# The residual of a feed-forward block: fp32 product with the identity, or a transposition that opens the accumulation

## The chip, the cores and the metric

The kernel runs on one core of a Trainium2 chip. TensorE multiplies, VectorE, ScalarE and GpSimd do the elementwise work, SyncE issues most of the DMAs. The metric is the device time of one execution in microseconds (us).

## The reference

x has shape (32, 256, 256): 32 batches of 256 nodes with 256 features. One adjacency matrix (256, 256) serves all of them. Four graph layers follow one another, each with a residual and a layer norm. What the change touches is in the first:

```
out = elu(gat_heads(h, adj, W_out, a_out))          # h: output of four attention heads
ffn = relu(out @ w1 + b1) @ w2 + b2
y   = ffn + out                                     # this residual
x   = layernorm(x + layernorm(y) * gamma + beta)
...
x   = layernorm(x + gnn(x, adj, W, b))              # layer 2
x   = layernorm(x + attention(x, adj, ...))         # layer 3, 8 heads of 32
x   = layernorm(x + gnn(x, adj, W, b))              # layer 4
```

All is computed and compared in fp32.

## The kernel before

A batch is 256 x 256, held as two tiles of 128 partitions. The work on a batch is cut into some hundred steps, and each engine has its own list of steps for an iteration (the functions `iteration` of each engine's block). An entry `on(i, s, step, ...)` runs the step for batch i - s, so five batches are in flight: iteration i starts batch i and does the feed-forward block of batch i - 1, layer 2 of batch i - 2, the attention of batch i - 3. The order within a list is written out by hand and each engine goes strictly through its own; semaphores join them. Each of the 8 PSUM banks holds a fixed rotation of results (`BANKS`); a step waits until its bank was read (`vacant`) and its inputs are there.

Most products are done in three passes over operands split in a high and a low part (`product3`, L1199, type fp32r). The transpositions (`transposes`, L1216) and some smaller products are done on plain fp32 operands, the feed-forward block among them.

The feed-forward block keeps `out` turned: `out2_t` has features on the partitions and nodes along the row. `feed_forward_1` (L1309) makes the hidden layer, turned as well; ScalarE applies the bias and relu and writes it to `hid` (L641, the tensor is `p2`, so rows call it `p`). `feed_forward_2` makes y with nodes on the partitions, in four parts of 128 x 128: for part (t, c) two products of `hid` with w2 (L1321), and a third with `out2_t` as the stationary operand and the identity as the moving one (L1323). This third product turns `out` back and adds it to the part in one go. The four parts lie side by side in one bank. VectorE then adds b2 (`feed_forward_sum`, L969) and takes the statistics of the norm.

TensorE's list around it: `turn_1` (head 1), `feed_forward_1`, `project_1` (1, 0), `feed_forward_2`, `turn_x3`, `project_1` (1, 1), `scores` 0, `attend_1` 0, `turn_1` 2, `own_and_messages_3` 0, `attend_1` 1, `own_and_messages_3` 1, `turn_1` 3; and at the head of the next iteration `attend_1` 2, `turn_3` 0, `project_v`, `turn_3` 1, `attend_1` 3, `turn_x1`. VectorE's norms are L958, its copies of the low part of turned tensors L871, its masked logits L889.

Of the kernel before, what the change touches and what calls it, by code (L numbers as in the profile page):

```python
# [114 lines left out]
def wait(eng, sem_value):  # L115
    sem, value, *bank = sem_value
    if value > 0 and not (bank and bank[0] in IMPLIED[eng.engine]):
        eng.wait_ge(sem, value)


def build(nc, x, xt, adj, adjt, w_heads, w_heads_t, w_out, w_out_t, a_columns, w1, w2, l1_wt, wq_t, wk_t, wv_t, wo_t,
# [7 lines left out]
    K = D // P  # L129
# [4 lines left out]
    with ExitStack() as ctx:  # L134
        def sb(name, shape, dt=F32):
            return ctx.enter_context(nc.sbuf_tensor(name, shape, dt))
# [18 lines left out]
        w1_s, w2_s, wo_s = sb("w1_s", [P, K, D]), sb("w2_s", [P, K, D]), sb("wo_s", [P, K, D])  # L155
        ident = sb("ident_s", [P, P])
# [29 lines left out]
        hid = p2  # L186
        low2, nmax2 = sb("low2", [P, T]), sb("nmax2", [P, T])
        sum2, inv2 = sb("sum2", [P, T]), sb("inv2", [P, T])
        out2_t = sb("out2_t", [P, K, N])
# [981 lines left out]
        def _(pe):  # L1171
# [34 lines left out]
            def rows_cut(t):  # L1206
                return slice(t * P, (t + 1) * P)
# [105 lines left out]
            def feed_forward_2(b):  # L1313

                wait(pe, banks.was_read("hid", b))
                wait(pe, banks.vacant("y", b))
                for t in range(T):
                    for c in range(K):
                        part = banks.half("y")[:, t, rows_cut(c)]
                        for k in range(K):  # L1320
                            nc.tensor.matmul(part, hid[:, k, rows_cut(t)], w2_s[:, k, rows_cut(c)],  # L1321
                                             start=(k == 0), stop=False)
                        ins = nc.tensor.matmul(part, out2_t[:, c, rows_cut(t)], ident[:], start=False, stop=True)  # L1323
                ins.then_inc(banks.filled("y", b)[0], 1)

            def own_and_messages(b, tile, t, rows_h, rows_l, turned, w_h, w_l):
# [107 lines left out]
            def iteration(i):  # L1434
# [37 lines left out]
                on(i, 1, feed_forward_1)  # L1472
                on(i, 0, project_1, 1, 0)
                on(i, 1, feed_forward_2)
                on(i, 3, turn_x3)
                on(i, 0, project_1, 1, 1)
# [59 lines left out]
```

## Time and profile before

| | |
|---|---|
| median of 3 runs | 1723.23 us (1717.67 to 1723.38) |
| the profiled execution's own time | 1715.24 us |
| its span, first to last instruction | 1713.3 us |
| TensorE busy, matmul | 1642.0 us (96%), 13184 instructions |
| ScalarE busy | 1373.1 us (80%) |
| VectorE busy | 1332.8 us (78%) |
| GpSimd busy | 1004.6 us (59%) |
| granted TensorE clock, mean | 0.987 |

The profiled execution took 8 us less than the median; the span leaves out 1.9 us of it. Busy time of a matmul counts from its start to its modelled end, and several are in the pipeline at once, so the distance from one start to the next is the price of a matmul, and not the duration in its row. Filling and emptying the row of batches take some 110 us at the start and 80 at the end; the rest is one pattern that repeats.

### The profile page before, as it was taken

To read this page: it belongs to the slowest core of one execution; us is meant where nothing else is said; L and a number is where in the kernel's file an instruction comes from. 1 tells how busy PE (TensorE), PEld (TensorE's weight loads), DVE (VectorE), ACT (ScalarE), POOL (GpSimd) and SP (SyncE) were. 2 spreads that over 40 slices of the span, in tenths; PEclk is the share of its full clock that TensorE was granted. 3 is DMA by queue.
4 is the path that set the end of the run, shared out by engine and by line. 5 is a ranking of instruction groups with operands and counts; after the bars stand their busy time and mean duration, and the time that the engine had idled before them with its cause. 6 is when DMAs were issued, how large, how long until landed. Compare 5 with 4: busy or idle time off the path is not lost.

```text
span 1713.3 us, 37727 instructions
## 1 busy us (share of the span) xinstructions
PE 1642.0 (96%) x13184; PEld 1443.3 (84%) x13184; DVE 1332.8 (78%) x4502; ACT 1373.1 (80%) x3755; POOL 1004.6 (59%) x937
## 2 busy tenths in 40 slices
PE   6789999999999999999999999999999999999985
PEld 5678898888889888889888888988888888888864
DVE  4467888877888887878888788888777888878774
ACT  4568888888888888888888888888888888888753
POOL 1356666555666555666655566665566665556643
PEclk9899999999999999999999999999999999999998
DMA  6000000000000000000000000000000000000000
GB/s 214 7 7 14 14 20 20 20 14 14 20 14 20 20 20 13 14 14 20 20 20 14 14 20 14 20 20 20 14 14 17 16 20 20 20 8 19 8 13 13
DMA packets 34348, 35.91 MB, mean 21 GB/s; under 512 B 2416, under 2 KB 33520, under 8 KB 34160
## 3 DMA queue, kind: packets, MB, share of 16 engines
q1 hardware_dynamic: 32416, 31.93, 6.1%
q8 instruction: 105, 1.72, 0.4%
q10 hardware_dynamic: 1744, 1.58, 0.3%
q14 instruction: 83, 0.68, 0.1%
HBM read 25.12 MB, written 8.39 MB: 20 GB/s over the span
## 4 chain that ended last, share of the span: by engine, by line
PE 79%; ACT 11%; DVE 5%; issue 3%; POOL 2%; DMA 1%; ACTq 0%; POOLq 0%; DVEq 0%
PE bank L1199 47%; PE bank L1216 12%; PE bank L1340 3%; PE bank L1321 3%; PE bank L1403 3%; PE bank L1376 3%; PE bank L1309 3%; DVE x L958 3%; ACT p L561 2%; ACT pt L602 2%; ACT g_key L543 2%; PE bank L1323 2%; ACT p L557 1%; ACT g_query L544 1%; ACT var_eps L509 1%
## 5 line engine op out<-in xcount | busy, mean ns | idle before, releaser
L375 POOL TENSOR_TENSOR p<-p,inv 128x512 f32<-128x512 f32 x416 | 444.2, 1068 | 358.1 <-DVE inv L923 356.0
L561 ACT ACTIVATE p<-p,nmax 128x256 f32<-128x256 f32 x832 | 414.0, 501 | 64.0 <-DVE nmax L889 56.0
L1216 PE MATMUL bank<-ident_s,p 128*128 128x128 f32 x1664 | 251.7, 278 | 8.9 <-POOL p L375 5.4
L1216 PEld LDWEIGHTS bank<-ident_s,p 128*128 128x128 f32 x1664 | 194.7, 142 | 41.5 <-POOL p L375 22.4
L889 DVE CUSTOM_DVE_ANT_0 p<-bank,att_mask 128x256 f32<-128x256 f32 x512 | 191.8, 416 | 21.5 <-PE bank L1216 14.7
L958 DVE TENSOR_SCALAR x<-x,mean_var,rstd 128x256 f32<-128x256 f32 x320 | 186.0, 623 | 28.8 <-POOL rstd L390 26.9
L390 POOL TENSOR_TENSOR rstd<-var_eps,minus_half 128x2 f32<-128x2 f32 x160 | 112.3, 702 | 153.5 <-ACT var_eps L509 153.5
L409 POOL TENSOR_TENSOR heads_l<-elu,heads_h 128x512 fp32r<-128x512 f32 x128 | 167.7, 1311 | 17.9 <-ACT heads_h L620 12.8
L889 DVE CUSTOM_DVE_ANT_0 p<-bank,gat_mask 128x256 f32<-128x256 f32 x320 | 122.4, 419 | 68.8 <-PE bank L1242 37.8
L1199 PE MATMUL bank<-pt_h,feats_h 128*128 128x256 f32 x512 | 153.1, 299 | 5.4 <-DVE pt_l L871 5.4
L561 ACT ACTIVATION_READ_ACCUMULATOR p<-p,nmax 128x1 f32 x832 | 158.2, 190 | 0.0
L1199 PE MATMUL bank<-wout_h,heads_h 128*128 128x258 f32 x512 | 148.1, 289 | 4.7 <-POOL heads_l L409 4.7
L602 ACT ACTIVATE pt<-bank 128x512 f32<-128x512 f32 x256 | 147.5, 577 | 4.5 <-PE bank L1216 4.5
L1199 PE MATMUL bank<-wout_l,heads_h 128*128 128x258 f32 x512 | 145.3, 284 | 0.0
L1199 PE MATMUL bank<-wout_h,heads_l 128*128 128x258 f32 x512 | 145.2, 284 | 0.0
L1199 PE MATMUL bank<-pt_h,feats_l 128*128 128x256 f32 x512 | 144.7, 283 | 0.0
L1199 PE MATMUL bank<-pt_l,feats_h 128*128 128x256 f32 x512 | 144.4, 282 | 0.0
L923 DVE RECIPROCAL inv<-sum 128x2 f32<-128x2 f32 x416 | 66.3, 159 | 75.2 <-ACT p L561 73.8
L948 DVE BATCH_NORM_STATS2 stats<-x 128x6 f32<-128x256 f32 x320 | 118.3, 410 | 2.7 <-POOL x L405 1.5
L1199 PE MATMUL bank<-wh_h,xt_h 128*128 128x512 f32 x256 | 118.3, 462 | 0.2 <-DVE wout_l L829 0.2
L1199 PEld LDWEIGHTS bank<-pt_h,feats_h 128*128 128x128 f32 x512 | 97.3, 190 | 12.0 <-DVE pt_l L871 6.4
L1199 PE MATMUL bank<-wh_h,xt_l 128*128 128x512 f32 x256 | 103.6, 405 | 0.0
(167 smaller groups left out, 5300.1 us busy)
## 6 DMA issues: line engine op xcount, KB each, us to landing
xt_l_given<-in_xt_dram SPq DMA_DIRECT2D x32, 256.0 KB, 2.7
x_s<-in_x_dram SPq DMA_DIRECT2D x32, 256.0 KB, 2.7
out_dram<-x SPq DMA_DIRECT2D x32, 256.0 KB, 2.2
wout_l_given<-in_w_out_dram SPq DMA_DIRECT2D x2, 512.0 KB, 8.7
l_l_given<-in_l_wt_dram SPq DMA_DIRECT2D x4, 256.0 KB, 8.2
rows<-in_row_vectors_dram SPq DMA_DIRECT2D x1, 640.0 KB, 9.1
wh_l_given<-in_w_heads_dram ACTq DMA_DIRECT2D x2, 256.0 KB, 4.6
wh_l_given<-in_w_heads_dram SPq DMA_DIRECT2D x2, 256.0 KB, 4.2
```

Of the source, the lines that this page charges most:

```text
L375: nc.gpsimd.tensor_tensor(probs, probs, spread(inv), ALU.mult).then_inc(done, 1)
L390: nc.gpsimd.tensor_tensor(rstd[:, i], var_eps[:, i], minus_half[:], ALU.pow).then_inc(rstd_ready[i], 1)
L409: nc.gpsimd.tensor_tensor(heads_l[:, 2 * h:2 * h + 2], elu1[:, h % 2], heads_h[:, 2 * h:2 * h + 2].bitcast(F32), ALU.subtract).then_inc(he ...
L561: last = nc.scalar.activation(probs[:, t], probs[:, t], ACT.Exp, bias=nmax[:, t:t + 1], scale=scale, accum_out=sums[:, t:t + 1])
L602: nc.scalar.activation(pt3[:, h % PT3], banks.half(f"t3_{h}"), ACT.Copy)\
L889: last = nc.vector.tensor_tensor_reduce(e[:, t], banks.half(tile)[:, t], mask[:, t], 1.0, 3e38, ALU.add, ALU.min, low[:, t:t + 1])
L923: nc.vector.reciprocal(inv, sums).then_inc(ready, 1)
L948: last = nc.vector.bn_stats(stats[:, i, t], src[:, t])
L958: last = nc.vector.tensor_scalar(buf[:, t], buf[:, t], mean_var[:, i, t, 0:1], rstd[:, i, t:t + 1], ALU.subtract, ALU.mult)
L1199: ins = nc.tensor.matmul(out_ap, a(k), c(k), start=(n == 0), stop=(n == 3 * tiles - 1))
L1216: ins = nc.tensor.transpose(banks.half(tile)[:, k, rows_cut(t)], src[:, t, rows_cut(k)], ident[:])
L1309: ins = nc.tensor.matmul(banks.half("hid")[:, m], w1_s[:, k, rows_cut(m)], out2_t[:, k], start=(k == 0), stop=(k == K - 1))
```

## The change

In each of the four parts of y, the residual comes first in place of last, and it comes as a transposition (`is_transpose=True`) of the same `out2_t` tile, with the same identity. It opens the accumulation (`start=True`), and the two products with w2 are added to it. The semaphore that tells of the full bank is incremented by the last product of w2 now.

```diff
                 for t in range(T):
                     for c in range(K):
                         part = banks.half("y")[:, t, rows_cut(c)]
+                        nc.tensor.matmul(part, out2_t[:, c, rows_cut(t)], ident[:], start=True, stop=False, is_transpose=True)
                         for k in range(K):
-                            nc.tensor.matmul(part, hid[:, k, rows_cut(t)], w2_s[:, k, rows_cut(c)],
-                                             start=(k == 0), stop=False)
-                        ins = nc.tensor.matmul(part, out2_t[:, c, rows_cut(t)], ident[:], start=False, stop=True)
+                            ins = nc.tensor.matmul(part, hid[:, k, rows_cut(t)], w2_s[:, k, rows_cut(c)],
+                                                   start=False, stop=(k == K - 1))
                 ins.then_inc(banks.filled("y", b)[0], 1)
```

TensorE's order at this step, in an iteration of the full pattern, with the two semaphores that it waits for (read5: y's bank was read; read1: the hidden layer was taken from its bank and written). Rows with - are before, with + after; `w_s` is w2, `p` the hidden layer, `out_t` the residual:

```order
-L1321 MATMUL bank<-w_s,p 128x128 [waits read5,read1]
-L1321 MATMUL bank<-w_s,p 128x128
-L1323 MATMUL bank<-ident_s,out_t 128x128
-L1321 MATMUL bank<-w_s,p 128x128 x2
-L1323 MATMUL bank<-ident_s,out_t 128x128
...
+L1320 MATMUL bank<-ident_s,out_t 128x128 [waits read5,read1]
+L1322 MATMUL bank<-w_s,p 128x128 x2
+L1320 MATMUL bank<-ident_s,out_t 128x128
+L1322 MATMUL bank<-w_s,p 128x128 x2
...
 L1216 MATMUL bank<-ident_s,x 128x128 [waits x3_ready]
 L1216 MATMUL bank<-ident_s,x 128x128 x3
```

In each part the product with the identity has moved ahead of the two with w2, the waits stand ahead of the first instruction as before, and what follows (the transpositions of x3) is unchanged. The lists of the other engines are the same in both.

## Rows read from the trace of the kernel before

**Rows 1.** The page's first part: busy time, share, instructions of each engine.
```profile
PE 1642.0 (96%) x13184; PEld 1443.3 (84%) x13184; DVE 1332.8 (78%) x4502; ACT 1373.1 (80%) x3755; POOL 1004.6 (59%) x937
```

**Rows 2.** Busy time of PE, PEld, DVE, ACT, POOL in one stretch; clock, DMA share, GB/s.
```profile
112.00:1635.00 1523.00, 1508.01 (x12308) 1332.86 (x12306) 1233.65 (x4193) 1274.13 (x3509) 935.18 (x868) 1.00 0.06 17
```

**Rows 3.** The page's chain that ended last, by line.
```profile
PE bank L1199 47%; PE bank L1216 12%; PE bank L1340 3%; PE bank L1321 3%; PE bank L1403 3%; PE bank L1376 3%; PE bank L1309 3%; DVE x L958 3%; ACT p L561 2%; ACT pt L602 2%; ACT g_key L543 2%; PE bank L1323 2%; ACT p L557 1%; ACT g_query L544 1%; ACT var_eps L509 1%
```

**Rows 4.** The chain in order of time, 800 to 860: start, length, piece.
```profile
810.60 0.23 PE bank L1299 x2
...
818.86 1.09 PE bank L1216 x8
...
829.96 0.44 PE bank L1321 x4
...
832.41 0.22 PE bank L1323 x2
```

**Rows 5.** What TensorE waited for, 400 to 1400: total, times, longest.
```profile
PE bank L1216 <- DVE x L958: 5.0, 20, 0.3
```

**Rows 6.** Timeline of PE and DVE at turn_x2: start, length, instructions, idle before.
```profile
818.86 0.66 PE L1216 MATMUL bank<-ident_s,x 128*128 128x128 f32 x4 [0.25 <-DVE x L958]
...
869.31 0.66 PE L1216 MATMUL bank<-ident_s,x 128*128 128x128 f32 x4 [0.25 <-DVE x L958]
...
867.80 1.45 DVE L958 TENSOR_SCALAR x<-x,mean_var,rstd 128x256 f32<-128x256 f32 x2
```

**Rows 7.** Timeline of PE at feed_forward_2, 829 to 833.
```profile
829.80 0.61 PE L1321 MATMUL bank<-w_s,p 128*128 128x128 f32 x4
...
832.25 0.39 PE L1323 MATMUL bank<-ident_s,out_t 128*128 128x128 f32 x2
832.47 0.60 PE L1216 MATMUL bank<-ident_s,x 128*128 128x128 f32 x4
```

**Rows 8.** Groups by line and form: busy, mean ns, idle before.
```profile
L1323 PE MATMUL bank<-ident_s,out_t 128*128 128x128 f32 x256 | 49.5, 275 | 0.0
...
L1216 PE MATMUL bank<-ident_s,p 128*128 128x128 f32 x1664 | 251.7, 278 | 8.9 <-POOL p L375 5.4 <-ACT pt L602 3.0 <-DVE x L991 0.4
```

**Rows 9.** Timeline of PE, transpositions and fp32 products, 826 to 829.
```profile
826.24 0.60 PE L1216 MATMUL bank<-ident_s,p 128*128 128x128 f32 x4
826.67 1.89 PE L1309 MATMUL bank<-out_t,w_s 128*128 128x256 f32 x8
```

**Rows 10.** Timeline of PE, the narrow transpositions, 860 to 861.5.
```profile
860.89 0.38 PE L1299 MATMUL bank<-ident_s,coeff 128*4 128x128 f32 x2
861.03 0.36 PE L1199 MATMUL bank<-xt_h,wa_h 128*128 128x256 f32 x1
```

**Rows 11.** Timeline of DVE, the reader of y.
```profile
832.88 0.69 DVE L969 TENSOR_TENSOR x<-bank,rows 128x512 f32<-128x512 f32 x1
```

**Rows 12.** Timeline of DVE and of the weight loads (PEld) that need its results.
```profile
830.44 0.73 DVE L958 TENSOR_SCALAR x<-x,mean_var,rstd 128x256 f32<-128x256 f32 x2 [0.29 <-POOL rstd L390]
...
832.36 0.47 PEld L1216 LDWEIGHTS bank<-ident_s,x 128*128 128x128 f32 x4
...
840.91 0.67 DVE L871 TENSOR_TENSOR pt_l<-bank,pt_h 128x512 fp32r<-128x512 f32 x1
...
841.86 0.19 PEld L1199 LDWEIGHTS bank<-pt_h,feats_h 128*128 128x128 f32 x1
...
845.16 1.44 DVE L958 TENSOR_SCALAR x<-x,mean_var,rstd 128x256 f32<-128x256 f32 x2
...
847.04 0.35 PEld L1216 LDWEIGHTS bank<-ident_s,x 128*128 128x128 f32 x3
```

**Rows 13.** DVE's logits at 835; waits of DVE and ACT, 400 to 1400.
```profile
835.42 0.42 DVE L889 CUSTOM_DVE_ANT_0 p<-bank,att_mask 128x256 f32<-128x256 f32 x1 [0.20 <-PE bank L1376]
...
DVE p L889 <- PE bank L1376: 4.1, 20, 0.2
...
DVE xrt_l L871 <- ACT xrt_h L669: 16.1, 19, 0.9
...
ACT x3t_h L681 <- PE bank L1216: 15.5, 20, 0.8
```

## The prediction

> **What bounds the kernel now.** I read the busy shares first: TensorE 1642.0 us of a span of 1713.3, or 96%; ScalarE and VectorE have 80% and 78%, GpSimd 59% [rows 1]. The stretch in which all 32 batches are in flight shows it more sharply: of 1523.00 us TensorE is busy 1508.01 (99%), at a granted clock of 1.00, the 2.4 GHz level [rows 2]. The chain that ended last comes next. The second feed-forward product stands in it among the large lines, L1321 with 3% and L1323 with 2% [rows 3]. In one iteration, in order of time, all twelve products of that step are on the chain, one behind the other (the first two, 0.44 us for four records, and the last, 0.22 for two, of eight such pieces) [rows 4]. Last came the waits: between 400 and 1400 us TensorE waits for one thing alone, the layer norm that feeds the transpositions of x2, 5.0 us over 20 iterations, 0.25 each [rows 5, 6]. An iteration takes 869.31 - 818.86 = 50.45 us [rows 6], and what is taken off TensorE's row of work there ought to be taken off the time, as long as the other engines can deliver that much earlier.
>
> **What the change does, part by part.** Each of the four parts of y (128x128) was made of two fp32 products with w2 and one fp32 product of the residual with the identity. The timeline of the step shows what one product costs: from the first record at 829.80 to the first of the next step at 832.47 are 2.67 us, for 24 records of 12 products: 0.111 us a record, 0.2225 a product [rows 7]. Each product is two records, each with its own weight load: L1323 has 256 matmuls for 128 products [rows 8]. The identity costs just what w2 does.
>
> The transposition that takes its place is a form the kernel already uses. For the softmax's p L1216 has 1664 matmuls [rows 8], and per batch the code turns 13 such blocks of four (8 of p3, 4 of p1, one of p2): 13 x 4 x 32 = 1664, so a transposition is one record. Its duration is given as 278 ns, but that counts in the pipeline's depth; what counts is the distance between starts. Four of them run from 826.24 to 826.67, where an fp32 product starts: 0.43 us, 0.108 each [rows 9]. So
>
> - removed, per batch: 4 x 0.2225 = 0.89 us;
> - added, per batch: 4 x 0.108 = 0.43 us;
> - net 0.46 us of TensorE a batch, x 32 = 14.7 us.
>
> The changed step has eight places where the array goes from one mode to the other, up from one or none. Both directions stand in the rows. From transposition to fp32 product: the last of the four starts at 826.24 + 3 x 0.108 and the product 0.11 behind it, no gap [rows 9]. From fp32 to transposition: the last two records of L1323 start at 832.25, and the transpositions at 832.47, two records' time later, again no gap [rows 7]. What no row shows is the two modes on one PSUM region inside one accumulation. The two bounds: nothing, as with two products into the same region (L1321 and L1323 run at an even 0.111), or the full wait for the earlier one's end, 0.272 - 0.108 = 0.16 us for each switch (the duration in place of the distance). I take nothing, since that is what both neighbouring switches and all accumulating products show. A transposition could also be cheaper than 0.108: two with a result of four partitions take 0.14, 0.07 each [rows 10]. That would be 0.04 x 128 = 5 us more; I keep it for the range only.
>
> The waits don't move. Read5 and read1 (y's bank is free, hid is written) stood ahead of the first product and now stand ahead of the first transposition; the transposition reads out2_t, which the step before on this engine already needed. No row of VectorE, ScalarE, GpSimd or the DMA queue moves. The reader of y, the sum on L969, doesn't gain: at 832.88 it starts with no idle time before it, behind other work of VectorE [rows 11], so the 0.46 us are TensorE's alone at first.
>
> **What is late next.** Behind the step TensorE comes to three places earlier, at which it needs VectorE. For each I take the time between the end of VectorE's instruction and the weight load that needs it. Where TensorE really waits that distance is 0.06 (the norm ends 867.80 + 1.45 = 869.25, the transposition starts 869.31 [rows 6]), so I take 0.06 off as signalling.
>
> - turn_x3: norm ends 830.44 + 0.73 = 831.17, load 832.36: 1.13 us to spare.
> - attend_1 of head 2 (pt_l, L871): 840.91 + 0.67 = 841.58 to 841.86: 0.22 to spare.
> - turn_x1: norm ends 845.16 + 1.44 = 846.60, load 847.04: 0.38 to spare.
>
> All six rows are [rows 12].
>
> The last two hang on VectorE's run of work that begins with the logits of head 0 at 835.42, and VectorE was idle for 0.20 us before that, waiting for TensorE's scores; so in each of 20 iterations [rows 13]. When the scores come 0.46 earlier, that run starts 0.20 earlier, right behind VectorE's instruction before it. ScalarE follows too: it idled up to 0.8 us for the turned x3 in each iteration. So VectorE lags by 0.46 - 0.20 = 0.26 us. That fits within the 0.38 and misses the 0.22 by 0.04. In some 30 iterations this costs 1.2 us. After turn_x1 VectorE waits for ScalarE's copy of the turned x (16.1 us, 19 times) and from there on both run behind TensorE again [rows 13], and the wait at turn_x2 begins, in the chain, with TensorE's own transpositions of the coefficients (L1299, at 810.60), so it stays at 0.25 [rows 4].
>
> **Sum.** 14.7 - 1.2 = 13.5 us. Against the profiled execution's own 1715.24 us that is 1701.7. The median of the runs is 1723.23, 8 us over the profiled one; from it the same gain leads to 1709.7, or 0.78% less.
>
> **The page that speaks against it.** The rows say 0.108 us from start to start. The Trainium skill, page "TensorE: Matmul & The Clock Gate", section "Part 4: PE-mode transpose", gives about 275 ns for one in a kernel's context, laid mostly to the access latency, and says that transposing doesn't count as activity for the clock. By the first, if 275 ns were occupancy, four would cost 1.10 us in place of 0.89 and the kernel would lose 0.21 x 32 = 6.7 us; the trace has nearly that figure as the duration (278 ns) and shows that it is not the pace. Against the second stand the 52 transpositions of p per batch [rows 8] within a stretch at clock 1.00 [rows 2]; four more are little beside the 12308 / (1523 / 50.45) = 408 records of an iteration.
>
> **The rivals.**
>
> - *VectorE doesn't follow.* If its run from 835.42 holds its place (its 0.20 us idle is filled by something that I don't see), attend_1 of head 2 waits 0.46 - 0.22 = 0.24 us in each of 30 iterations: 7.2 of 14.7 us are given back, gain 7.5, time 1715.7 (0.44%, within the bound). For it: VectorE has no idle time between 835.42 and 846.5. Against: the row names TensorE as what it waited for, and for nothing else.
> - *The mode switch drains.* Within a part, the first product waits for the end of the transposition into the same region, and each transposition for the end of the product before it: 2 x 0.16 = 0.32 us a part, less the 0.115 saved: 0.21 x 128 = +27 us, 1750: slower. It loses from 0.115 us of drain a part, and is over the bound of 0.5% (8.6 us) from 0.18. One side alone would give +6 us, 1729. For it: no row has the two modes in one region. Against: both switches between regions run without a gap.
> - *The transposition occupies what its duration says* (the rule of the page above, as a mechanism: 0.278 in place of 0.2225 us): +0.055 x 128 = +7 us, 1730.
> - *More than the sum:* the wait at turn_x2 (0.25 us on the engine) falls away too, 0.25 x 31 = 7.8 us more: 1702.
> - *The change doesn't do what it says:* a transposition within an accumulation is run as the same two passes. Then nothing moves, 1723. The built program lists one instruction for either, so it doesn't tell; the same flag on L1216 gives one record.
>
> **How the numbers follow.** Forecast 68%, VectorE doesn't follow 15%, drain 5%, occupancy 2%, more than the sum 6%, no effect 4%. The forecast's own range is 1704 to 1715, the runs' spread (1717.67 to 1723.38) being most of it; with the first and the fourth rival the range is 1699 to 1718. A measurement of this kernel can tell about 0.5% from no change. The forecast's 0.78% lies above that, though not by much: of its 68% I put 59 on faster and 9 on the same. Faster is then 59 + 6 (more than the sum) + 3 (of the first rival) = 68, the same 9 + 12 (the rest of the first rival) + 2 (occupancy, +0.4%) + 4 (no effect) = 27, slower 5 (drain).
>
> **What would show it.** The new L1320 has 128 matmuls in place of 256, starting 0.11 us apart from their neighbours, and TensorE has 13184 - 128 = 13056 in all. The step takes 2.21 us from its first record to the next step's, in place of 2.67. The iteration is 50.0 us. VectorE's wait for L1376 disappears, its start at the logits moves by 0.20 against the step before; attend_1 of head 2 and turn_x1 keep their distances within some hundredths of zero. I am wrong if the records behind L1320 start over 0.15 us after it, if the clock falls below 1.00 in mid-kernel, or if TensorE shows a new wait of over 0.1 us an iteration at L871 or L958.

## The result, and the profile after

The changed kernel is slower: 1735.5 us median of 5 runs (1730.72 to 1736.57), against 1719.38 of the kernel before on the same chip (1714.57 to 1723.38). The ratio is 1.01, with a 95% interval of 1.0077 to 1.0123. The forecast was 0.992. The profiled execution has a span of 1733.9 us.

The page's first part, and its chain by engine (shares of the span), of the changed kernel:

```profile
PE 1641.3 (95%) x13056; PEld 1434.3 (83%) x13056; DVE 1358.6 (78%) x4502; ACT 1376.3 (79%) x3755; POOL 1002.7 (58%) x937
...
PE 69%; ACT 15%; DVE 10%; issue 5%; POOL 1%; DMA 1%; ACTq 0%; POOLq 0%; DVEq 0%
```

TensorE has the 128 matmuls less that were forecast (13184 in [rows 1]). But VectorE, whose list of instructions is the same, is busy for 25.8 us longer. The stretch from 112 to 1635 us (columns as in [rows 2]) shows TensorE busy for 1489.92 us where it had 1508.01, still at a granted clock of 1.00, the 2.4 GHz level:

```profile
112.00:1635.00 1523.00, 1489.92 (x12075) 1309.15 (x12075) 1249.28 (x4162) 1268.48 (x3489) 926.95 (x862) 1.00 0.06 16
```

The changed step itself, in TensorE's timeline (start, length, instructions), answering [rows 7]:

```profile
838.90 0.27 PE L1320 MATMUL bank<-ident_s,out_t 128*128 128x128 f32 x1
839.01 0.61 PE L1322 MATMUL bank<-w_s,p 128*128 128x128 f32 x4
839.45 0.27 PE L1320 MATMUL bank<-ident_s,out_t 128*128 128x128 f32 x1
...
841.12 0.60 PE L1216 MATMUL bank<-ident_s,x 128*128 128x128 f32 x4
```

From 838.90 to 841.12 are 2.22 us, in place of 2.67: the step is as short as forecast. The product starts 0.11 us behind the transposition into the same region, and the next transposition 0.11 behind the start of the products' last record (839.01 + 4 x 0.11 = 839.45). Neither waits for the other to drain.

The loss is behind it. What TensorE waited for between 400 and 1400 us (total, times, longest):

```profile
PE bank L1376 <- DVE x L969: 14.2, 19, 0.8
PE bank L1216 <- DVE x L958: 5.3, 20, 0.3
```

The second row is the known one [rows 5]. The first is new: the scores (L1376) need y's bank, which L969 empties, and TensorE stands still for L969 in 19 iterations, 0.75 us each. The same place on VectorE and on GpSimd, in the changed kernel:

```profile
841.85 0.15 DVE L923 RECIPROCAL inv<-sum 128x2 f32<-128x2 f32 x1
841.92 1.19 DVE L894 SCALAR_TENSOR_TENSOR nmax<-low 128x2 f32<-128x2 f32 x1
843.04 0.68 DVE L969 TENSOR_TENSOR x<-bank,rows 128x512 f32<-128x512 f32 x1
...
841.80 1.29 POOL L427 TENSOR_TENSOR x<-x,l_db 128x512 f32<-128x512 f32 x1 [2.30 <-PE bank L1216]
```

and in the kernel before:

```profile
832.83 0.14 DVE L894 SCALAR_TENSOR_TENSOR nmax<-low 128x2 f32<-128x2 f32 x1
...
833.16 1.29 POOL L427 TENSOR_TENSOR x<-x,l_db 128x512 f32<-128x512 f32 x1 [2.75 <-PE bank L1216]
```

L894 computes the negated maximum of head 3, two columns of 128 partitions. It took 0.14 us and takes 1.19. L427 is GpSimd's sum of x3 and a constant, both in SBUF, which waits for the transpositions of x3, the step right behind the changed one on TensorE. It was 0.33 us behind L894 and is now 0.12 ahead of it, because TensorE is 0.46 us earlier. And L894 ends at 843.11, as L427 does (843.09). L894 has one SBUF tile as both of its inputs.

**Theory (port):** both instructions want one way into SBUF that VectorE's second SBUF input and GpSimd share; whichever comes first keeps it to its end. The Trainium skill, page "SBUF — State Buffer", section "Who interferes with whom", states this rule (an instruction of VectorE with two SBUF inputs contends with a GpSimd instruction that reads SBUF, and the first to issue blocks the other fully). **Rival (PSUM):** the bank that was filled by a transposition and products is ready late or read slowly, and L894's length is only where the profile books it.

### The profile page after: what moved, and what is told of

Its sections match the earlier page's. It is cut to its first block, busy times and chain, and to the rows that moved or that the text cites. A ratio compares the mean times of both kernels' runs of the same rounds, so it can differ in the third digit from the quotient of the medians.

```text
span 1733.9 us, 37471 instructions
## 1 busy us (share of the span) xinstructions
PE 1641.3 (95%) x13056; PEld 1434.3 (83%) x13056; DVE 1358.6 (78%) x4502; ACT 1376.3 (79%) x3755; POOL 1002.7 (58%) x937
## 4 chain that ended last, share of the span: by engine, by line
PE 69%; ACT 15%; DVE 10%; issue 5%; POOL 1%; DMA 1%; ACTq 0%; POOLq 0%; DVEq 0%
PE bank L1199 43%; PE bank L1216 11%; ACT p L561 4%; PE bank L1340 3%; PE bank L1376 3%; PE bank L1309 3%; PE bank L1403 3%; DVE x L958 3%; DVE nmax L894 2%; ACT pt L602 2%; ACT g_key L543 2%; ACT q_h L657 1%; DVE feats_l L857 1%; ACT var_eps L509 1%; ACT p L557 1%
## 5 line engine op out<-in xcount | busy, mean ns | idle before, releaser
L375 POOL TENSOR_TENSOR p<-p,inv 128x512 f32<-128x512 f32 x416 | 443.2, 1068 | 364.4 <-DVE inv L923 364.3
L390 POOL TENSOR_TENSOR rstd<-var_eps,minus_half 128x2 f32<-128x2 f32 x160 | 112.2, 702 | 183.6 <-ACT var_eps L509 183.5
L958 DVE TENSOR_SCALAR x<-x,mean_var,rstd 128x256 f32<-128x256 f32 x320 | 185.0, 621 | 27.4 <-POOL rstd L390 25.5
L1199 PEld LDWEIGHTS bank<-wout_h,heads_h 128*128 128x128 f32 x512 | 97.5, 190 | 9.5 <-issue 4.9
```

Source lines behind the costliest of these rows:

```text
L375: nc.gpsimd.tensor_tensor(probs, probs, spread(inv), ALU.mult).then_inc(done, 1)
L390: nc.gpsimd.tensor_tensor(rstd[:, i], var_eps[:, i], minus_half[:], ALU.pow).then_inc(rstd_ready[i], 1)
L958: last = nc.vector.tensor_scalar(buf[:, t], buf[:, t], mean_var[:, i, t, 0:1], rstd[:, i, t:t + 1], ALU.subtract, ALU.mult)
L1199: ins = nc.tensor.matmul(out_ap, a(k), c(k), start=(n == 0), stop=(n == 3 * tiles - 1))
```

## The experiments

An iteration is the mean distance of the transpositions of the coefficients (L1299) in the timeline of the profiled execution, over 24 iterations of the full pattern: 50.44 us before, 51.08 in the changed kernel. The ratio is to the kernel before, with its 95% interval.

| kernel | L894 of head 3, us | iteration, us | ratio |
|---|---|---|---|
| before | 0.14 | 50.44 | 1 |
| changed | 1.19 | 51.08 | 1.01 (1.0077 to 1.0123) |
| changed, L894 earlier | 0.16 | 50.00 | 0.9908 (0.9876 to 0.994) |
| changed, GpSimd waits | 0.14 | 50.25 | 0.9961 (0.994 to 0.9981) |
| before, no residual | 0.75 | 50.62 | 1.0014 (0.9995 to 1.0032) |
| before, L894 later | 1.05 | 51.27 | 1.0143 (1.011 to 1.0176) |
| changed, L894 with one input | 0.13 | 49.99 | 0.9925 (0.9897 to 0.9952) |
| changed, transpositions twice | 0.14 | 50.42 | 1.0 (0.9977 to 1.0022) |
| before, L894 earlier | 0.16 | 50.44 | 0.999 (0.9973 to 1.0008) |
| changed, one transposition more | 0.14 | 50.05 | 0.994 (0.9917 to 0.9962) |
| before, L894 and norm earlier | 0.16 | 49.97 | 0.9887 (0.9867 to 0.9908) |
| changed, L894 and norm earlier | 0.15 | 49.51 | 0.9801 (0.9779 to 0.9823) |

### Move the small instruction away

```diff
                 on(i, 0, logits_1, 3)
+                on(i, 0, negated_max_1, 3)
                 on(i, 3, norm_3)
                 ...
                 on(i, 0, inverse_1, 2)
-                on(i, 0, negated_max_1, 3)
                 on(i, 1, feed_forward_sum)
```

> The changed kernel, with one step of VectorE moved: the negated maximum of head 3 (L894, two columns) goes right behind that head's logits, away from the place just ahead of the sum that reads y. PORT theory: in the changed kernel L894 stands still for 1.2 us because GpSimd's x3 + const (L427) has started 0.12 us before it and both want the same way into SBUF; L427 starts earlier there because the transposed x3 comes earlier. Moved, L894 runs 2 us before L427: all 160 of them under 0.25 us, TensorE's wait for L969 (22.1 us in 30 times) gone, an iteration of about 50.0 us, ratio to the kernel before 0.990 to 0.994. PSUM theory: a bank filled by a transposition and products is ready late or read slowly, and the long L894 is only where the profile books it: L969 stays late by 1 us, ratio 1.01 as in the changed kernel.

Measured: 1702.14 us, ratio 0.9908. L894 over all its 160 instances (min/median/max, ns), and all that TensorE waited for between 400 and 1400 us:

```profile
L894 DVE SCALAR_TENSOR_TENSOR nmax<-low x160: 126/154/211, 25.4 to 1604.8; 128x2 f32<-128x2 f32 x160
...
PE bank L1216 <- DVE x L958: 5.0, 20, 0.3
```

The transpositions in PSUM are untouched, and the loss is gone. The PSUM theory falls. L427 runs beside other work of VectorE now, such as the sum L969, which has one of its inputs in PSUM and takes 0.67 us as before:

```profile
822.97 0.67 DVE L969 TENSOR_TENSOR x<-bank,rows 128x512 f32<-128x512 f32 x1
...
822.85 1.30 POOL L427 TENSOR_TENSOR x<-x,l_db 128x512 f32<-128x512 f32 x1 [2.30 <-PE bank L1216]
```

### Hold GpSimd back instead

```diff
             def x3_const(b):
                 wait(pool, banks.filled("x3t", b))
+                pool.wait_ge(nmax1_ready, min(b + 4, B) * H)
```

> The changed kernel, with one wait more on GpSimd: x3 + const (L427) starts only when the negated maximum of head 3 (L894) of that iteration is done. VectorE's order is untouched. PORT: L894 back to 0.14 us, L427 starts some 0.2 us behind it, TensorE's wait for L969 gone, ratio 0.990 to 0.995. PSUM: 1.01, with the wait for L969 of 0.7 us an iteration unchanged.

Measured: 0.9961. VectorE's list is untouched, L894 is back at 0.14 us and the wait for L969 has gone. But an iteration is 50.25 us and not 50.0: the missing 0.25 is another chain. GpSimd's L427 starts later now, and so does its inverse root (L390) two instructions on; VectorE's first norm waits for that, which it hadn't to:

```profile
839.61 0.16 DVE L924 RECIPROCAL inv<-sum 128x2 f32<-128x2 f32 x1
839.88 1.48 DVE L959 TENSOR_SCALAR x<-x,mean_var,rstd 128x256 f32<-128x256 f32 x2
...
839.15 0.70 POOL L390 TENSOR_TENSOR rstd<-var_eps,minus_half 128x2 f32<-128x2 f32 x1
```

(Lines of this kernel behind L427 count one up.) The norm starts 0.19 us later than right behind the reciprocal (0.08 after its start, as elsewhere), and its followers with it; TensorE then loses 0.18 us at own_and_messages_3 and 0.07 at attend_1 of head 2, by its timeline laid over that of the kernel above.

### Less work, no transposition

The residual product is left out of the kernel before; its y lacks the residual.

```diff
                         for k in range(K):
-                            nc.tensor.matmul(part, hid[:, k, rows_cut(t)], w2_s[:, k, rows_cut(c)],
-                                             start=(k == 0), stop=False)
-                        ins = nc.tensor.matmul(part, out2_t[:, c, rows_cut(t)], ident[:], start=False, stop=True)
+                            ins = nc.tensor.matmul(part, hid[:, k, rows_cut(t)], w2_s[:, k, rows_cut(c)],
+                                             start=(k == 0), stop=(k == K - 1))
```

> The kernel before, without the residual product (L1323 left out, so y lacks the residual): eight fp32 products, no transposition in the bank. TensorE has 0.89 us less per iteration. PORT: L427 comes 0.89 us earlier, 0.56 us ahead of L894, and blocks it for the rest of its 1.29 us: L894 0.6 to 0.8 us long, the sum L969 late by 0.6, TensorE waits about 0.7 us for it before the scores, so of 28 us only 3 to 8 are gained: ratio 0.995 to 0.999. PSUM (nothing of it without a transposition): L894 0.14 us, ratio 0.984 to 0.987.

Measured: 1.0014. TensorE has 0.89 us less to do in each iteration, and nothing is won:

```profile
686.28 0.75 DVE L894 SCALAR_TENSOR_TENSOR nmax<-low 128x2 f32<-128x2 f32 x1
686.95 0.68 DVE L969 TENSOR_TENSOR x<-bank,rows 128x512 f32<-128x512 f32 x1
...
685.72 1.29 POOL L427 TENSOR_TENSOR x<-x,l_db 128x512 f32<-128x512 f32 x1 [1.86 <-PE bank L1216]
```

The mechanism is as expected: L427 is 0.56 us ahead, L894 takes the rest of its 1.29. The gain was expected at 3 to 8 us and was none. The wait for L969 has about the size that was expected (14.8 us, 20 times), but the places after it were left out of that sum: by TensorE's timeline laid over that of the kernel before, it loses 0.80 us at the scores, 0.16 at own_and_messages_3 and 0.09 at attend_1 of head 2, 1.05 in all against the 0.89 saved.

### The collision without any change on TensorE

```diff
-                on(i, 0, negated_max_1, 3)
                 on(i, 1, feed_forward_sum)
+                on(i, 0, negated_max_1, 3)
                 on(i, 1, stats_0)
```

> The kernel before (fp32 product with the identity), with L894 of head 3 moved behind the sum L969, to where GpSimd's L427 is running. PORT: L894 of head 3 takes 0.8 to 1.1 us there although TensorE's work is unchanged; VectorE's run behind it starts 0.9 us later, more than the 0.2 to 0.4 us that TensorE's next places have to spare: ratio 1.005 to 1.02. PSUM: L894 0.14 us, ratio 1.000.

Measured: 1.0143. In the kernel with the fp32 product, L894 starts 0.26 us after L427 and takes 1.05:

```profile
693.23 1.05 DVE L894 SCALAR_TENSOR_TENSOR nmax<-low 128x2 f32<-128x2 f32 x1
...
692.97 1.29 POOL L427 TENSOR_TENSOR x<-x,l_db 128x512 f32<-128x512 f32 x1 [2.75 <-PE bank L1216]
```

Here L969 is ahead of L894, so the scores don't wait; laid over the kernel before, TensorE loses 0.72 us at own_and_messages_3 and 0.09 at attend_1 of head 2.

### Same place, another form

```diff
             def negated_max(low, nmax, done):
-                nc.vector.scalar_tensor_tensor(out=nmax, in0=low, scalar=SLOPE, in1=low, op0=ALU.mult, op1=ALU.min)\
+                nc.vector.tensor_reduce(nmax, low.unsqueeze(2), AX.X, ALU.min)\
                     .then_inc(done, 1)
```

> The changed kernel, all in its place, only the form of L894 changed: in place of scalar_tensor_tensor with the same SBUF tile as both inputs, a tensor_reduce (min over an axis of one element) with one SBUF input. It leaves out the factor of the leaky slope, so the shift under the softmax's exponential is another, which cancels. PORT theory, in its strict form (it is the second SBUF input that has to wait for GpSimd): L894 stays under 0.25 us although L427 is running beside it as in the changed kernel, TensorE's wait for L969 goes, an iteration takes about 50.25 us as in the run in which GpSimd waits, ratio 0.994 to 0.998. If VectorE is held by something else at that point (a lagging semaphore, any access beside GpSimd), L894 stays at 1.2 us and the ratio at 1.01.

Measured: 0.9925, an iteration of 49.99 us. This run bears on why L894 waits, and not only on that it does:

```profile
683.94 0.13 DVE L894 TENSOR_REDUCE nmax<-low 128x2 f32<-128x2 f32 x1
683.99 0.68 DVE L969 TENSOR_TENSOR x<-bank,rows 128x512 f32<-128x512 f32 x1
...
683.81 1.29 POOL L427 TENSOR_TENSOR x<-x,l_db 128x512 f32<-128x512 f32 x1 [2.29 <-PE bank L1216]
```

L427 starts 0.13 us ahead, as in the changed kernel, and the instruction with one SBUF input runs through beside it in 0.13 us. By the rule of the Trainium skill named above, of the two SBUF inputs, this had to come out so; the trace agrees. An iteration is a quarter of a microsecond shorter than I had expected (50.25 us); unlike in the run in which GpSimd waits, nothing holds GpSimd here.

The run changes two things at once, the number of SBUF inputs and the operation. The trace of the changed kernel parts them: L937 is the same operation as L894 was, with one input in SBUF and one in PSUM. It starts 0.50 us behind GpSimd's L405 and ends ahead of it, at its usual length, and none of the 128 instances is longer than 0.69 us:

```profile
849.44 0.67 DVE L937 SCALAR_TENSOR_TENSOR elu<-elu,bank 128x512 f32<-128x512 f32 x1
...
848.94 1.29 POOL L405 TENSOR_TENSOR x<-x,x_s 128x512 f32<-128x512 f32 x1
...
L937 DVE SCALAR_TENSOR_TENSOR elu<-elu,bank x128: 652/670/689, 41.7 to 1626.7; 128x512 f32<-128x512 f32 x128
```

So it isn't the operation that waits, but the second input in SBUF.

### More transpositions, less time

```diff
-                        nc.tensor.matmul(part, out2_t[:, c, rows_cut(t)], ident[:], start=True, stop=False, is_transpose=True)
+                        nc.tensor.matmul(part, out2_t[:, c, rows_cut(t)], ident[:], start=True, stop=True, is_transpose=True)
+                        nc.tensor.matmul(part, out2_t[:, c, rows_cut(t)], ident[:], start=True, stop=False, is_transpose=True)
```

> The changed kernel with each of the four transpositions done twice into the same part (the first one alone, overwritten by the second, which opens the accumulation). The mode, the switches and the accumulation over a transposition are all still there, doubled; only the 0.43 us that TensorE had won are spent again (4 x 0.108). PORT: L427 comes as late as in the kernel before, L894 is back at 0.14 to 0.3 us, no wait for L969: an iteration of 50.3 to 50.5 us, ratio 0.998 to 1.001: more work, and faster than the changed kernel by 1%. If the transpositions themselves cost the time: 1.02.

Measured: 1.0, and L894 of head 3 at 0.14 us, 0.31 ahead of L427. The changed kernel with twice the transpositions is 1% faster than the changed kernel.

With only one of the four doubled (the same edit for t = c = 0 alone):

> The changed kernel with one of its four transpositions done twice: TensorE spends 0.11 us of the 0.46 that it had won. In the changed kernel L427 starts 0.12 us ahead of L894; here the two start within 0.02 us of each other. PORT: whoever is first decides, so L894 of head 3 is either 0.14 us throughout (ratio 0.993 to 0.996) or still 1.2 to 1.3 us (ratio 1.012 to 1.014), or some of either over the 32 batches; no value between 0.3 and 1 us in any. If the loss grew evenly with how early TensorE is, L894 would be about 0.9 us and the ratio 1.007.

Measured: 0.994. Here the two instructions start together:

```profile
734.37 0.14 DVE L894 SCALAR_TENSOR_TENSOR nmax<-low 128x2 f32<-128x2 f32 x1
734.43 0.68 DVE L969 TENSOR_TENSOR x<-bank,rows 128x512 f32<-128x512 f32 x1
...
734.35 1.32 POOL L427 TENSOR_TENSOR x<-x,l_db 128x512 f32<-128x512 f32 x1 [2.40 <-PE bank L1216]
```

L894 is 0.14 us long in all 29 batches in which they meet, and now it is L427 that is 0.03 longer. In the changed kernel it is 1.17 to 1.20 in all 29. So 0.11 us more on TensorE per iteration, 3.5 us in all, make the kernel 1.6% faster (1.01 to 0.994). The loss comes as a step when the order turns, and doesn't grow evenly with how early TensorE is.

### Control, and the norm as a second case

> Control for the first experiment: the kernel before, with only the move of L894 of head 3 behind its logits. PORT with the sum of the prediction: the move is worth 0 to 0.1 us an iteration by itself, ratio 0.997 to 1.001, and the transposition makes the rest of the 0.9908 (0.46 us an iteration). If the move itself were the gain, this kernel would show 0.991 too.

Measured: 0.999 (0.9973 to 1.0008). The move of L894 is worth nothing by itself (the diff is that of the first experiment, on the kernel before). So the 0.9908 of the first experiment is the transposition's, within these intervals.

The rows of the kernel before hold the same collision elsewhere: the pair of norm instructions (L958) takes 0.73 us at turn_x3 and 1.44 or 1.45 at turn_x1 and turn_x2 [rows 6, 12]. There GpSimd's product (L375) has started just behind the first of the pair. Since TensorE waits for the one at turn_x2, I moved that norm ahead of the instruction that releases GpSimd, in the kernel of the first experiment:

```diff
+                on(i, 2, norm_2)
                 on(i, 1, inverse_2)
                 on(i, 0, negated_max_1, 0)
-                on(i, 2, norm_2)
```

> The first experiment's kernel, and the second norm (L958 before turn_x2) moved ahead of inverse_2 on VectorE. In the kernel before, that norm takes 1.45 us for its pair in place of 0.73, since GpSimd's L375, released by inverse_2, starts 0.11 us behind it, and TensorE waits for it, 0.41 us later from start to start in every iteration. PORT (the same way into SBUF): ahead of it the pair takes 0.73 us, the wait at turn_x2 goes, inverse_2 and the product behind it come 0.35 us later and just in time for turn_2: an iteration of 49.6 to 49.7 us against 50.0 of the first experiment, ratio 0.982 to 0.987. If the norm's length has nothing to do with GpSimd: 1.45 us in the new place too, ratio 0.990.

Measured: 1685.68 us, 0.9801, the best kernel, a little faster than the 0.982 to 0.987 that were expected. VectorE and GpSimd at that place:

```profile
755.73 0.73 DVE L958 TENSOR_SCALAR x<-x,mean_var,rstd 128x256 f32<-128x256 f32 x2
756.38 0.16 DVE L923 RECIPROCAL inv<-sum 128x2 f32<-128x2 f32 x1
...
756.61 1.04 POOL L375 TENSOR_TENSOR p<-p,inv 128x512 f32<-128x512 f32 x1 [3.35 <-DVE inv L923]
```

and TensorE in the stretch 400 to 1400 us (length; busy time; clock), in which it waits for nothing at all:

```profile
400.00:1400.00 1000.00, 1000.00 (x8212) 1.00 0.06 17
```

The same two moves with the fp32 product of the kernel before:

> Control for the best kernel: both moves on VectorE (L894 of head 3 behind its logits, the second norm ahead of inverse_2), but the residual as the fp32 product of the kernel before. With the move of L894 worth nothing by itself (0.999) and the norm's move 0.49 us an iteration in the kernel with transpositions: an iteration of 49.95 to 50.05 us, ratio 0.988 to 0.992; what then separates it from 0.9801 is the transposition's 0.46 us an iteration, on a TensorE that waits for nothing. If the norm's move needs the transposition's slack to work: nearer 1.0.

Measured: 0.9887, an iteration of 49.97 us. Between these two kernels lies the transposition alone, 49.97 - 49.51 = 0.46 us an iteration: the term of the prediction.

## Why the prediction was wrong, point by point

- **What bounds the kernel.** Right: TensorE, at a granted clock of 1.00 in the full pattern of all kernels.
- **The price of the change.** Right in each term: a record less per part, 2.22 us for the step, no cost at any of the eight switches of mode, none in one PSUM region. The rival of the drain, the one on the slower side, fell, and with it occupancy and no effect. The two sentences of the Trainium skill that I weighed (275 ns for a transposition, no activity for the clock) made no difference here: the new ones stand 0.11 us from their neighbours, and the granted clock stayed at 1.00.
- **What is late next.** This is the step that failed. I followed TensorE's 0.46 us to VectorE and took VectorE's instructions at their length in the trace before. I wrote that no row of GpSimd moves, and that holds for the order of its list, but not for time: the first to get the 0.46 us is GpSimd's L427, which waits for turn_x3. The distance that mattered stood in the trace before: L894 at 832.83, L427 at 833.16, 0.33 us, less than the 0.46 that were to be taken off. None of my groups of rows showed GpSimd's own timeline. And the price stood in my own rows: the pairs of norms of 0.73 and 1.44 us, the same instructions on the same shapes [rows 12], which I used as durations and did not ask about. Nor were the scores, where the loss begins, among my three places. Before, L969 is done with y's bank at 832.88 + 0.69 = 833.57 [rows 11] and the scores start at 834.41:

```profile
834.41 0.39 PE L1376 MATMUL bank<-k_h,q_h 32*128 32x256 f32 x4
```

  That is 0.78 us to spare, counted as I counted the others. Take off the 0.46 and the 1.05 by which L894 grew, and 0.73 are missing; the wait measured is 14.2 / 19 = 0.75.
- **The size.** In the changed kernel TensorE loses 0.82 us an iteration at the scores, 0.17 at own_and_messages_3 and 0.09 at attend_1 of head 2 (its timeline laid over that of the first experiment): 1.08. Between two starts it is nearly the same: from turn_x3 to turn_x1 it takes 856.83 - 841.12 = 15.71 us, and 836.81 - 822.16 = 14.65 in the experiment, 1.06 less. The 1.08 less the 0.46 make 0.62 us an iteration; measured are 51.08 - 50.44 = 0.64.

```profile
841.12 0.60 PE L1216 MATMUL bank<-ident_s,x 128*128 128x128 f32 x4
856.83 0.60 PE L1216 MATMUL bank<-ident_s,x 128*128 128x128 f32 x4
```

- **VectorE's lag.** The 0.04 us that I took for attend_1 did not come: with the collision out of the way (49.99 and 50.00 us) the gain was the full 0.44 to 0.45, so 14.7 was the better sum than 13.5. The first rival (VectorE holds its place and TensorE waits for it) came nearest to what happened, but at another place and for another reason, and I had bounded its price by what TensorE had won. That bound was false: VectorE didn't stay where it was, it went back by 1.05 us.
- **The signs of being wrong.** None of the three that I named came: the records behind L1320 start 0.11 us after it, the granted clock stayed at 1.00, and TensorE has no new wait at L871 or L958. The new wait is for L969.
- **The chances.** Slower had 5%, all of it on the drain. A wait that an engine off the path can add by taking a shared way into SBUF was no rival of mine.

## What to carry to other kernels

When a step on the bounding engine gets shorter, shift everything that waits for it, on every engine, and look for pairs of VectorE and GpSimd instructions that change their order in time. Here the distance was 0.33 us: a gain of 0.35 (one transposition more) did no harm, one of 0.46 did. One instruction that appears with two lengths on the same shape was, in this kernel, a collision that was there already. Two cures worked: to move the small instruction in its own list, and to give it a form with one SBUF input. A change that loses by this should be tried again with the collision moved before it is dropped: here 1.01 became 0.991. With a second one removed it is 0.980, of which the kernel before gets 0.989 without the transposition.

## What the runs showed of the hardware

A VectorE instruction of two columns with two SBUF inputs stands still until a GpSimd tensor_tensor over SBUF that started before it has ended. In three kernels the start behind L427 and the length add up to the same: 0.12 + 1.19, 0.26 + 1.05, 0.56 + 0.75, each 1.31 us, L427's 1.29 and 0.02. At 0.01 to 0.02 us behind it by the profile's starts, it still got through in 0.14 us, and L427 took 1.31 to 1.33. I hadn't expected the full length for so small an instruction, nor that the order of two starts 0.1 us apart would decide over 1.6% of a kernel's time.

The norm (tensor_scalar, one SBUF tensor and two columns of scalars, fp32) collides too, though it has one tensor input: 1.45 us for the pair beside L375, 0.73 ahead of it. The Trainium skill, page "SBUF — State Buffer", section "Who interferes with whom", counts tensor_scalar among the operations with a two-port mode that can contend. The runs show that the norm is slowed beside GpSimd; they don't show by which port.
